# A third group of dense blocks in the third propagation of a graph network, and its last chunk of nodes alone

**Profiler page.** How to read it: one execution, slowest core, us unless ns; L and a number is a source line. 1 busy time by engine, 2 the same in 40 slices (tenths; PEclk the granted TensorE clock), 3 DMA queues, 4 the chain that set the end, 5 groups by cost and what they waited for, 6 DMA issues and landing times.

```text
span 1088.2 us, 16322 instructions
## 1 busy us (share of the span) xinstructions
PE 938.6 (86%) x5490; PEld 699.8 (64%) x5490; DVE 525.4 (48%) x1693; ACT 271.8 (25%) x610; POOL 793.7 (73%) x834
## 2 busy tenths in 40 slices
PE   0879899899997998999999888798998899878677
PEld 0447677677675777888888665556666567656445
DVE  9757566577623122233323336675645656321222
ACT  6222131212011022333325441131221311111233
POOL 4777777777774777777777777777777777777772
PEclk9889999999999999999999996899999999998899
DMA  8563746644346555674744465333433643333342
GB/s 278 184 211 110 219 120 203 211 119 118 109 117 196 165 161 159 185 218 141 226 123 131 122 206 160 102 113 101 113 114 103 191 141 112 112 116 102 111 121 63
DMA packets 96831, 160.75 MB, mean 148 GB/s; under 512 B 15528, under 2 KB 70503, under 8 KB 96616
## 3 DMA queue, kind: packets, MB, share of 16 engines
q0 software_dynamic: 38592, 105.43, 33.6%
q1 hardware_dynamic: 58151, 54.21, 16.1%
HBM read 132.44 MB, written 27.14 MB: 147 GB/s over the span
## 4 chain that ended last, share of the span: by engine, by line
PE 77%; DVE 10%; issue 7%; ACT 2%; DVEq 1%; DMA 1%; POOL 0%; ACTq 0%; POOLq 0%
PE dense_ps L1922 29%; PE build_ps L1872 13%; PE quad_ps L1644 8%; PE window_ps L1657 4%; PE ps_a L1757 3%; PE ps_a L1707 2%; DVE part L1207 2%; PE ps_b L1757 2%; PE ps_a L1741 2%; PE ps_c L1741 2%; PE ps_c L1730 2%; PE ps_b L1730 2%; PE ps_c L1757 2%; PE ps_a L1767 1%; DVE keyed L1194 1%
## 5 line engine op out<-in xcount | busy, mean ns | idle before, releaser
L783 POOL DMA_INDIRECT rows<-table_messages,msg_idx x332 | 324.6, 978 | 102.5 <-issue 100.0
L783 POOL DMA_INDIRECT rows<-table_hidden,src_idx x236 | 229.1, 971 | 84.4 <-issue 71.0
L783 POOL DMA_INDIRECT rows<-table_mid,src_idx x236 | 227.1, 962 | 86.8 <-issue 69.5
L1922 PE MATMUL dense_ps<-part,front 128*128 128x256 f32 (+1 forms) x1000 | 225.3, 373 | 1.5 <-DVE acc L1227 0.9
L1207 DVE TENSOR_TENSOR part<-build_ps,part 128x300 f32 (+1 forms) x292 | 132.2, 453 | 187.6 <-PE build_ps L1872 168.2
L1872 PE MATMUL build_ps<-keyed,lo_hot 128*128 128x300 f32 (+1 forms) x584 | 198.3, 446 | 19.2 <-DVE part L1207 12.1
L1922 PEld LDWEIGHTS dense_ps<-part,front 128*128 128x128 f32 x1000 | 187.2, 193 | 29.5 <-issue 11.0
L1063 DVE TENSOR_TENSOR acc<-window_ps,acc 128x192 f32 x102 | 35.9, 352 | 289.2 <-PE window_ps L1657 288.9
L1644 PE MATMUL quad_ps<-rows,sel 128*32 128x256 f32 x1608 | 134.8, 404 | 46.5 <-issue 37.7
L1872 PEld LDWEIGHTS build_ps<-keyed,lo_hot 128*128 128x128 f32 x584 | 105.4, 202 | 77.3 <-issue 39.0
L1922 PE MATMUL dense_ps<-part,back 128*128 128x216 f32 (+1 forms) x600 | 129.2, 366 | 3.0 <-DVE acc L1227 3.0
(11 more groups left out here) (246 smaller groups left out, 931.7 us busy)
## 6 DMA issues: line engine op xcount, KB each, us to landing
kept_parts<-part SPq DMA_DIRECT2D x4, 2700.0 KB, 12.4
part<-kept_parts SPq DMA_DIRECT2D x20, 540.0 KB, 7.2
table_messages<-out_rows SPq DMA_DIRECT2D x21, 256.0 KB
rows<-table_messages,msg_idx POOLq DMA_INDIRECT x332
rows<-table_hidden,src_idx POOLq DMA_INDIRECT x236
rows<-table_mid,src_idx POOLq DMA_INDIRECT x236
front<-x SPq DMA_DIRECT2D x5, 640.0 KB, 7.3
table_hidden<-back SPq DMA_DIRECT2D x5, 640.0 KB, 3.4
```

What stands on the lines that cost most here:

```text
L783: pool.indirect_dma_start(rows[:, slot, s, :], None, source[:, :], bass.IndirectOffsetOnAxis(ap=index, axis=0))\
L1922: last = nc.tensor.matmul(dense_ps[:, k * WINDOW:k * WINDOW + w], table_rows[:, c, k * P:(k + 1) * P], parts[own.place][:, c, 0:w], start= ...
```

**Starting point.**

| | before |
|---|---|
| time, median of 3 | 1092.89 us (1089.64 to 1093.85) |
| profiled execution | 1089.97 us, span 1088.2 us |
| PE busy | 938.6 us (86%) |
| PEld (weight loads, overlap PE) busy | 699.8 us (64%) |
| DVE busy | 525.4 us (48%) |
| ACT busy | 271.8 us (25%) |
| POOL busy | 793.7 us (73%) |
| mean granted clock of TensorE | 0.961 |

**Computes.**

```python
h = relu(layernorm(x))
for W in (W1, W2):                       # propagations one and two
    h = segment_sum((h @ W)[src] * edge_weight[:, None], dst)
x = x + h
h = relu(layernorm(x))
S = h[src]                               # propagation three
msgs = where(edge_type == r, relu(relu(S @ W_rel[r].T + b_rel[r]) @ W_rel[r].T + b_rel[r]))   # r = 0, 1
agg = segment_sum(msgs, dst)
i, f, g, o = split(agg @ W_ih.T + b_ih + b_hh, 4)
hn = sigmoid(o) * tanh(sigmoid(i) * tanh(g))
x = x + relu(relu(hn @ W1.T + b1) @ W2.T + b2) @ W3.T + b3
```

**Patch.** Tiles are moved from gathering to building in propagation three: 79 quads instead of 83, and a third built group of 16 tiles with a window of 160 nodes, built and multiplied for both relations. The first four groups become 28, 28, 24 and 16 tiles with windows of 248, 248, 216 and 160 (they were 24 tiles each, 216 wide), for all propagations. The slots of builds, products, clears and chunk chains are laid out anew. The chunk chain that ends the kernel is chunk 19 alone (it was the pair 19 and 20); chunk 21 no longer goes alone, and the special order of the last units falls away. The rest of the diff adapts bounds and columns to these sizes.

```diff
-PASS_QUADS = (59, 59, 83)
+PASS_QUADS = (59, 59, 79)
 FIRST_BUILT = 236
 BUILT = COLS - FIRST_BUILT
-SMALL, LARGE = 24, 30
-GROUP_TILES = (SMALL, SMALL, SMALL, SMALL, LARGE, LARGE)
-GROUP_WINDOW = (216, 216, 216, 216, 256, 256)
+GROUP_TILES = (28, 28, 24, 16, 30, 30)
+GROUP_WINDOW = (248, 248, 216, 160, 256, 256)
 GROUPS_BUILT = len(GROUP_TILES)
-SMALL_GROUPS = 4
-FIRST_LARGE = FIRST_BUILT + SMALL_GROUPS * SMALL
-THIRD_BUILT = COLS - FIRST_LARGE
+
+SIZE_RUNS = ((0, 2, 236, 292), (2, 3, 292, 316), (3, 4, 316, 332), (4, 6, 332, 392))
+THIRD_GROUPS = 3
+THIRD_BUILT = sum(GROUP_TILES[-THIRD_GROUPS:])
...
-BUILDS = (Building(0, -2, 8, 0, None, 0), Building(0, 6, 9, 1, None, 1), Building(0, 15, 9, 2, None, 0),
-          Building(0, 24, 9, 3, None, 1), Building(0, 33, 9, 4, None, 0), Building(0, 42, 9, 5, None, 1),
+BUILDS = (Building(0, -2, 8, 0, None, 0), Building(0, 6, 10, 1, None, 1), Building(0, 16, 9, 2, None, 0),
+          Building(0, 25, 7, 3, None, 1), Building(0, 32, 9, 4, None, 0), Building(0, 41, 10, 5, None, 1),
           Building(2, 0, 5, LATE_GROUP, None, LATE_PLACE),
-          Building(2, 5, 10, 4, 0, 1), Building(2, 15, 12, 5, 0, 0), Building(2, 29, 13, 4, 1, 1),
-          Building(2, 42, 13, 5, 1, 0))
+          Building(2, 5, 4, 3, 0, 1), Building(2, 9, 10, 4, 0, 0), Building(2, 19, 11, 5, 0, 1),
+          Building(2, 30, 8, 3, 1, 0), Building(2, 38, 10, 4, 1, 1), Building(2, 48, 11, 5, 1, 0))
...
-PRODUCTS = (Product(0, 6, 9, 0, 0), Product(0, 15, 9, 1, 1), Product(0, 24, 9, 0, 2), Product(0, 33, 9, 1, 3),
-            Product(0, 42, 9, 0, 4), Product(0, 51, 7, 1, 5),
-            Product(1, -2, 6, 1, 5), Product(1, 4, 9, 0, 4), Product(1, 13, 9, 1, 3), Product(1, 22, 9, 0, 2),
-            Product(1, 31, 9, 1, 1), Product(1, 40, 8, 0, 0),
-            Product(2, 15, 13, 1, 7), Product(2, 28, 13, 0, 8), Product(2, 43, 13, 1, 9), Product(2, 56, 13, 0, 10))
+PRODUCTS = (Product(0, 6, 9, 0, 0), Product(0, 16, 8, 1, 1), Product(0, 25, 6, 0, 2), Product(0, 32, 8, 1, 3),
+            Product(0, 41, 9, 0, 4), Product(0, 51, 7, 1, 5),
+            Product(1, -2, 6, 1, 5), Product(1, 4, 9, 0, 4), Product(1, 13, 7, 1, 3), Product(1, 21, 8, 0, 2),
+            Product(1, 29, 9, 1, 1), Product(1, 38, 10, 0, 0),
+            Product(2, 9, 9, 1, 7), Product(2, 19, 10, 0, 8), Product(2, 30, 7, 1, 9), Product(2, 40, 7, 0, 10),
+            Product(2, 48, 10, 1, 11), Product(2, 59, 7, 0, 12))
...
-TAIL_UNITS = {39: 40, 40: 41, 41: 39}
-SHORT_UNIT = 41
-TAIL_QUADS = {80: (40, 0), 81: (41, 0), 82: (41, 1)}
-
-
-
-BOTH = (14, 14, 21)
+
+BOTH = (14, 14, 19)
 
 STARTS = ({4 * c + 6: c for c in range(14)}, {4 * c + 6: c for c in range(14)}, {4 * c + 9: c for c in range(0, 18, 2)})
 STARTS[0].update({16: 15, 24: 16, 36: 17, 40: 18, 44: 19, 52: 20, 56: 21, 59: 22, 60: 23, 61: 24, 62: 14})
-STARTS[1].update({4: 24, 16: 23, 20: 22, 24: 21, 28: 20, 32: 19, 40: 18, 44: 17, 48: 16, 52: 15, 61: 14})
-STARTS[2].update({69: 22, 77: 18, 80: 21, 88: 19})
+STARTS[1].update({4: 24, 16: 23, 20: 22, 24: 21, 32: 20, 36: 19, 40: 18, 44: 17, 48: 16, 52: 15, 61: 14})
+STARTS[2].update({61: 20, 69: 22, 77: 18, 88: 19})
 PAIRS = len(STARTS[2])
 
-STEPS = {18: (0, 1, 2, 3, 3, 4), 21: (0, 1, 1, 2, 2, 3)}
+
+STEPS = {16: (0, 1, 2, 3, 3, 4), 18: (0, 0, 1)}
 ORDER = tuple(tuple(starts[q] for q in sorted(starts)) for starts in STARTS)
 
 NEEDS = ({14: 1, 15: 1, 16: 2, 17: 3, 18: 3, 19: 4, 20: 5, 21: 5, 22: 6, 23: 6, 24: 6},
-         {24: 7, 23: 8, 22: 8, 21: 9, 20: 9, 19: 10, 18: 11, 17: 11, 16: 12, 15: 12, 14: 12},
-         {18: 16, 19: 16, 21: 16, 22: 16})
+         {24: 7, 23: 8, 22: 8, 21: 9, 20: 10, 19: 10, 18: 11, 17: 11, 16: 12, 15: 12, 14: 12},
+         {18: 18, 19: 18, 20: 17, 22: 18})
...
-        def early(c):
-
-            return c == 18
-
         def third_bank(n, c, i):
-            return (dense_ps, build_ps[0])[i] if early(c) else (ps_b, ps_c)[i][last_pair(n)]
+            return (ps_b, ps_c)[i][last_pair(n)]
 
         def pair_of(c):
-            return {18: (18, CHUNKS - 1), 21: (21,)}.get(c, (c, c + 1))
+            return {18: (18, CHUNKS - 1), 19: (19,)}.get(c, (c, c + 1))
...
-                sp.wait_ge(piece_applied, PIECES * (FIRST_THIRD + PARTS * r))
+                sp.wait_ge(piece_applied, PIECES * (FIRST_THIRD + THIRD_GROUPS * r))
...
                     output_bias(b, d)
+                    lstm_out(a, c)
                     cell_state(b, d)
+                    lstm_out(b, d)
                     result(a, c)
-                    lstm_out(b, d)
                     result(b, d)
...
                     gate_product(b, d, 0)
                     gate_product(b, d, 1)
+                    gate_product(b, d, 2)
+                    mlp_first(a, c)
+                    mlp_first(b, d)
+                    mlp_second(a, c)
+                    mlp_second(b, d)
                     mlp_third(a, c)
-                    gate_product(b, d, 2)
-                    mlp_first(b, d)
-                    mlp_second(b, d)
                     mlp_third(b, d)
```

More of the change, by code:

```diff
@@ L61 @@
 AHEAD = 4
-LIMITS = 14
-CHECKS = 12
+LIMITS = 13
+BOUNDS = 11
+CHECKS = 16
 PARTS = 2
@@ L66 @@
 PIECE = CHUNKS // PIECES
-assert sum(GROUP_TILES) == BUILT and THIRD_BUILT == 2 * LARGE
+assert sum(GROUP_TILES) == BUILT and PASS_QUADS[2] * QUAD == COLS - THIRD_BUILT
 LATE_FIRST, LATE_CHUNKS, EARLY_QUADS = 12, 3, 4
@@ L81 @@
 Building = namedtuple("Building", "prop first slots group relation place")
-BUILDS = (Building(0, -2, 8, 0, None, 0), Building(0, 6, 9, 1, None, 1), Building(0, 15, 9, 2, None, 0),
-          Building(0, 24, 9, 3, None, 1), Building(0, 33, 9, 4, None, 0), Building(0, 42, 9, 5, None, 1),
+BUILDS = (Building(0, -2, 8, 0, None, 0), Building(0, 6, 10, 1, None, 1), Building(0, 16, 9, 2, None, 0),
+          Building(0, 25, 7, 3, None, 1), Building(0, 32, 9, 4, None, 0), Building(0, 41, 10, 5, None, 1),
           Building(2, 0, 5, LATE_GROUP, None, LATE_PLACE),
-          Building(2, 5, 10, 4, 0, 1), Building(2, 15, 12, 5, 0, 0), Building(2, 29, 13, 4, 1, 1),
-          Building(2, 42, 13, 5, 1, 0))
+          Building(2, 5, 4, 3, 0, 1), Building(2, 9, 10, 4, 0, 0), Building(2, 19, 11, 5, 0, 1),
+          Building(2, 30, 8, 3, 1, 0), Building(2, 38, 10, 4, 1, 1), Building(2, 48, 11, 5, 1, 0))
 BEFORE = 4
-CLEARS = (None, (0, 3, 3), (0, 12, 4), (0, 21, 4), (0, 30, 4), (0, 39, 4), (1, 50, 2), (1, 43, 5), (2, 10, 4),
-          (2, 25, 3), (2, 38, 3))
+CLEARS = (None, (0, 3, 3), (0, 12, 4), (0, 21, 4), (0, 29, 3), (0, 37, 4), (1, 50, 2), (1, 43, 5), (2, 6, 3),
+          (2, 16, 3), (2, 27, 3), (2, 35, 3), (2, 45, 3))
 Product = namedtuple("Product", "prop first slots place build")
-PRODUCTS = (Product(0, 6, 9, 0, 0), Product(0, 15, 9, 1, 1), Product(0, 24, 9, 0, 2), Product(0, 33, 9, 1, 3),
-            Product(0, 42, 9, 0, 4), Product(0, 51, 7, 1, 5),
-            Product(1, -2, 6, 1, 5), Product(1, 4, 9, 0, 4), Product(1, 13, 9, 1, 3), Product(1, 22, 9, 0, 2),
-            Product(1, 31, 9, 1, 1), Product(1, 40, 8, 0, 0),
-            Product(2, 15, 13, 1, 7), Product(2, 28, 13, 0, 8), Product(2, 43, 13, 1, 9), Product(2, 56, 13, 0, 10))
+PRODUCTS = (Product(0, 6, 9, 0, 0), Product(0, 16, 8, 1, 1), Product(0, 25, 6, 0, 2), Product(0, 32, 8, 1, 3),
[4 more added lines that the diff above has]
+            Product(2, 48, 10, 1, 11), Product(2, 59, 7, 0, 12))
 LATE_BUILD = next(u for u, own in enumerate(BUILDS) if own.group == LATE_GROUP)
@@ L140 @@
 WEIGHT_SLOTS = (0, 1, 2)
-LAST_UNIT = PASS_UNITS[1] - 1
-LAST_START = (BOTH[1] + 1) * P - WIDE
+SHORT_UNITS = (PASS_UNITS[1] - 1, PASS_UNITS[2] - 1)
+SHORT_STARTS = ((BOTH[1] + 1) * P - WIDE, (BOTH[2] + 1) * P - WIDE)
 def take_unit(c):
@@ L202, in build @@
         spread = sb("spread", [P, 2, WIDE])
-        spread_key = sb("spread_key", [P, UNITS + 1])
-        unit_start = sb("unit_start", [1, UNITS + 1], I32)
+        spread_key = sb("spread_key", [P, UNITS + 2])
+        unit_start = sb("unit_start", [1, UNITS + 2], I32)
         src_idx = sb("src_idx", [P, COLS], I32)
@@ L231, in build @@
         first_root = sb("first_root", [P, 1])
-        flags = sb("flags", [P, LIMITS + 9])
+        flags = sb("flags", [P, LIMITS + BOUNDS])
         disorder = sb("disorder", [P, 1], I32)
@@ L259, in build @@
         shift = sb("shift", [P, CHUNKS])
-        centred = sb("centred", [P, D])
         lo_hot = sb("lo_hot", [P, AHEAD, P])
@@ L288, in build @@
                 starts = sb("starts", [P, COLS])
+                centred = sb("centred", [P, D])
                 flag_sum = sb("flag_sum", [P, 1])
@@ L295, in build @@
                 unit_gap = sb("unit_gap", [P, UNITS])
-                unit_first = sb("unit_first", [P, UNITS + 1])
+                unit_first = sb("unit_first", [P, UNITS + 2])
                 lane_i = sb("lane_i", [P, 1], I32)
@@ L400, in tiles_of, with unit_rows, unit_column @@
         def tiles_of(p, q):
-            n, h = unit_at(p, q)
-            u = unit_of(p, n)
```

(88 more changed lines are left out.)

**After the run.** Slower: a run takes 2.9% more time than it did.

| | before | after |
|---|---|---|
| time, median | 1091.27 us (4 runs, 1088.94 to 1093.85) | 1122.48 us (4 runs, 1118.34 to 1124.66) |
| profiled span | 1088.2 us | 1120.3 us |
| PE busy | 938.6 us | 971.7 us |
| POOL busy | 793.7 us | 779.4 us |
| mean granted clock of TensorE | 0.961 | 0.966 |

The change made the kernel slower: ratio 1.0286, 95% interval 1.0258 to 1.0314, about 31 us.

A forecast was written before the change was run, and what follows sets the result against it. POOL's gathers set the third propagation's pace before; after the change PE's added work would. PE 16 us longer to the last product, 7.5 us back behind it: 8 to 9 us slower, 1100 us, range 1078 to 1113.

The forecast's parts named there:

- The added work is about 50 us of PE: Third propagation: added builds and products, less what removed quads and overlap between neighbouring groups give back, net about 50 us.
- the added builds (22 forecast): Third propagation: 32 more tiles built on TensorE, at 0.68 us each, cost 22 us.
- the added products (37 forecast): Third propagation: 100 more dense products of width 160 on TensorE, at 0.37 us each, cost 37 us.
- the forecast's 4 us for it: Third propagation, up to the last product: TensorE's clock, 0.96 on the mean, may return 4 us.
- 8 us of remaining waits up to the last product: Third propagation: beside 334 us of PE work, 8 us of waits remain up to the last product, making 342 us.
- 39 us from 680 to 1000 us as room for work: PE is busy 281 of 320 us there; added work must go into that idle time, fewer quads taking 15 away.
- 16 us longer to the last product, 7.5 back behind it: Third propagation: 342 us against 325.5 to the last product; one quad fewer behind it and the shorter tail return 7.5.
- The last chunk alone shortens the tail by 2 to 3 us: Kernel's end: three gate products take 1.1 us each at 128 columns instead of about 2 at 256, saving 2 to 3 us.
- POOL set the pace before, and sixteen gathers fewer save 20.5 us if nothing else binds: Third propagation: gathers on POOL cost 1.28 us each and set the pace; sixteen fewer save 20.5 us if nothing else binds.
- Propagations one and two "about zero": First two propagations: they keep their 59 quads and nearly their total window, so the time changes by about zero.

**Why the forecast of 1100 us was wrong.**

The forecast was 8 to 9 us slower than before, with a range to 1113 us. The direction was right and the size was not: 31 us slower, 1122.48 us. The loss has two parts. About half is one wait of TensorE (PE) for a load that SyncE issued late; the forecast had no such term. The rest is the new group's own work, which costs more than the fewer gathers save: PE had less room for it than forecast, since its short waits came to 28 us where the forecast had 8.

**The main cause that the forecast didn't have: a wait of 15.7 us for the second message table, about half of the loss.** The messages of relation 1 are loaded over those of relation 0 once the last product of relation 0 has read them, and in SyncE's program this load stands behind the fourth store of a result. In the kernel before, that store went out at 854.8 us, ahead of the product's end at 859.6 us. With the new slots the product ended at 865.5 us and the store went out only at 876.7 us, so the load was issued at 877.15 us, 11.7 us after the product that it had to wait for, and PE stood from 879.7 to 895.4 us. With that load queued one store earlier, and nothing else changed, the kernel took 1106.37 us instead of 1122.48 us, 16 us less; with the load left out, 1103.18 us. Left out of the kernel before, it changed nothing (ratio 0.9997). So here the load costs time only where the store ahead of it is late. Of the 16.1 us between the two profiled executions 12.4 lie in the third propagation, as much as the wait lost (15.7 less 3.1 us); the other 3.7 lie ahead of it, where the edit changes nothing. The 1106.37 us are inside the forecast's range: this missing wait alone took the time out of it.

The Trainium skill, "DMA: Bandwidth & Descriptors", section "Anatomy of one DMA — SWDGE (gpsimd) path", says that DMA engines do not wait on semaphores and that any such wait happens on the issuing sequencer before dispatch. The trace agrees: SyncE issued the result's store at 876.73 us and the load 0.42 us later, though the load's own condition had been met since 865.5 us.

**"The added work is about 50 us of PE": too much by about 12 us.** The single terms are near: 21.5 us for the added builds (22 forecast) and 31.8 us for the added products (37 forecast). But PE's busy time grew by less than their sum. With the load out of the way, the kernel with the new group had 969.8 us of busy PE and the one without it 929.6 us: 40 us. The first of these lines is the kernel before, from 680 us to its last product, the second the changed kernel with the early load (length, then busy us of PE; granted clock third from the end):

```profile
680.00:1005.50 325.50, 286.36 (x1565) 202.15 (x1566) 170.33 (x523) 61.62 (x118) 248.16 (x254) 0.96 0.41 118
```
```profile
680.00:1033.30 353.30, 322.59 (x1799) 237.53 (x1798) 198.50 (x615) 73.75 (x128) 243.52 (x251) 0.98 0.37 108
```

PE's work to the last product rose from 286 to 323 us; the forecast had 334. The granted clock did rise, from 0.96 to 0.98, as the forecast's 4 us for it assumed; how many us that gave back no run shows by itself.

**"8 us of remaining waits up to the last product": the term that was mis-sized.** In the second line PE is idle 30.7 of 353.3 us, 3.1 us of it for the load. So some 28 us of other waits remained, not 8, and the stretch became 353 us, not 342; that it missed by only 11 us is luck, as the work was put 11 us too high. In the same stretch PE waited 9.0 us for VectorE's `gate_o`, 7.9 us for `acc` and 7.7 us for `part`. The forecast had counted the kernel's idle time before (39 us from 680 to 1000 us) as room for work, and 19.2 us of it were waits of these three kinds (6.5, 6.6 and 6.1 us). They did not shrink when work was added, they grew to 24.6 us.

**"16 us longer to the last product, 7.5 back behind it".** Measured in the changed kernel: 43.8 us longer (added at 1049.3 instead of 1005.5 us), 11.7 back. With the early load: 27.8 longer, 11.7 back. The part behind was paid better than forecast probably because POOL, which PE had held up, was as far ahead as its four slots allow by then; no run shows it.

**"The last chunk alone shortens the tail by 2 to 3 us": wrong.** From the last quad's product to the end it takes 17.8 us (1102.50 to 1120.3) against 16.8 us (1071.36 to 1088.2). Three gate products did become shorter, 1.05 us each instead of 1.9 to 2.0, but the third gate product of the pair before (1.99 us) now also lies behind the last quad, and so does that pair's MLP where it was a single chunk's.

**"POOL set the pace before, and sixteen gathers fewer save 20.5 us if nothing else binds": the first half stands, the second is a bound not reached.** With the new group's work left out (and the load), POOL waited for PE only 5.6 us, and the time was 1077.58 us, 11.5 us under the kernel before. With the group's work and without the load the kernel was 12.3 us above the kernel before. So the group costs about 24 us to save 11.5, and that is why the change loses even with its wait mended. With 80 of the group's 100 products left out, and the load, the time was 1091.70 us, 11.5 us less than with them, so PE's amount of work is a part of it. How the rest divides between PE's builds and VectorE's share of them was not tested. This is where the gathers' gain went: into a PE that was idle 12% of the time before (39 of 320 us) and needed half of that for its waits.

**Propagations one and two "about zero": not refuted.** The first quad of the third begins at 663.1 instead of 660.35 us. But in the four other profiled kernels that share the changed first two propagations it begins at 659.5, 660.8, 663.0 and 666.1 us, so 2.8 us is within what one execution differs from another.

What stays open: 80 of the 100 new products take 21.7 us of PE by their rows, but leaving them out gave 11.5 us by the medians. In the profiled executions the third propagation became 13.8 us shorter up to the last product and 4.4 us longer behind it. POOL still waited for PE 27.3 us in it, so PE still held it up, and why 8 of the 21.7 us are missing up to the last product is not explained. Nor is the spread of the kernel without the load (1098.22 to 1107.73 us) and of the one without the group (1072.35 to 1084.46 us).

**What to carry to other kernels.**

When work is moved between engines, look up each transfer whose buffer is reused, and follow it in the program of the engine that issues it: a load whose own condition is met still waits for everything queued ahead of it, and a new schedule that leaves that queue as it was can turn a hidden load into a hole in every engine. A wait that the profile puts down to "issue" has a semaphore in the program; look there first. And idle time is not all room: before moving work to an engine that is busy nearly 90% of a stretch, see how much of the rest is made of waits for other engines' replies, since those stayed here.

**What the runs showed of the hardware.**

- Behind both waits for the load TensorE worked at its lower clock at first. In the changed kernel PE stood from 879.7 us; from 880 to 900 us the mean granted clock was 0.57, and over the first seven products behind the wait it was 0.50, the lower of the two levels (1.2 GHz). These 160-wide products took 4.07 us, the next seven, at 1.00 (2.4 GHz), 2.06 us. The Trainium skill, "TensorE: Matmul & The Clock Gate", "Part 1: The HAM clock gate (the "warmup" mystery)", says that the default state is throttled and activity releases it; the trace agrees. Behind the wait of 3.1 us that was left with the load queued earlier, the first seven took the same 4.07 us at 0.50, so here the clock's price did not grow with the wait.
- A 3.2 MB load in four DMAs takes 17 to 18 us here, beside the gathers, and in the kernel before it costs nothing that shows in the time (ratio 0.9997 without it).
- A product of 160 columns costs 2.06 us for seven, 0.29 us each, where one of 256 columns costs 3.19 us for seven, 0.46 us each, both at a granted clock of 1.00. The line is from the timeline of the kernel with the new group's products thinned.

```profile
822.10 3.19 PE L1912 MATMUL dense_ps<-part,front 128*128 128x256 f32 x14
```
